# Routed experts: gathered rows transposed by DMAs that ScalarE issues, expert weights and residual rows loaded in single pieces

**Profiler page.** How to read it: one execution, slowest core, us unless ns; L and a number is a source line. 1 busy time by engine, 2 the same in 40 slices (tenths; PEclk the granted TensorE clock), 3 DMA queues, 4 the chain that set the end, 5 groups by cost and what they waited for, 6 DMA issues and landing times.

```text
span 1700.1 us, 31243 instructions
## 1 busy us (share of the span) xinstructions
PE 1509.6 (89%) x10681; PEld 970.0 (57%) x10682; DVE 1049.5 (62%) x1886; ACT 645.2 (38%) x1042; POOL 570.9 (34%) x533
## 2 busy tenths in 40 slices
PE   3533999999999999999999999989999999999960
PEld 2111666666666666566666666756666666666640
DVE  7858765776676676486577576645444554443347
ACT  3125433433443443442442342334343443333315
POOL 2232314224234233232332322410334434434428
PEclk9776999999999999999999999989999999999995
DMA  8004105204204203302312311352356556565595
GB/s 360 23 0 129 34 26 107 65 30 101 72 18 100 76 26 90 87 22 67 104 30 59 97 50 41 88 172 83 62 133 137 112 100 151 129 130 119 114 268 198
DMA packets 134811, 162.06 MB, mean 95 GB/s; under 512 B 81328, under 2 KB 81328, under 8 KB 133168
## 3 DMA queue, kind: packets, MB, share of 16 engines
q1 hardware_dynamic: 115776, 118.87, 23.7%
q0 software_dynamic: 18928, 41.76, 12.2%
HBM read 91.32 MB, written 53.54 MB: 85 GB/s over the span
## 4 chain that ended last, share of the span: by engine, by line
PE 69%; DVE 17%; issue 5%; DMA 4%; ACT 2%; POOL 1%; SPq 1%; POOLq 0%; DVEq 0%; ACTq 0%
PE bank L1076 15%; PE bank L1078 15%; PE bank L1077 15%; PE bank L1508 7%; PE bank L1510 7%; PE bank L1509 7%; DVE work L884 2%; DMA work<-xn_rows,tok 2%; DVE work L867 2%; PE bank L1518 2%; DVE work L772 2%; DVE expert_w L759 1%; PE bank L1546 1%; DVE bn_st L1479 1%; DVE expert_w L790 1%
## 5 line engine op out<-in xcount | busy, mean ns | idle before, releaser
L1076 PE MATMUL bank<-work,expert_w 128*128 128x256 f16 (+1 forms) x1792 | 535.8, 299 | 50.7 <-DMA work<-work 20.2
L1077 PE MATMUL bank<-work,expert_w 128*128 128x256 f16 (+1 forms) x1792 | 535.2, 299 | 0.0
L1078 PE MATMUL bank<-work,expert_w 128*128 128x256 f16 (+1 forms) x1792 | 534.8, 298 | 0.0
L1508 PE MATMUL bank<-expert_w,work 128*128 (+1 forms) x781 | 258.8, 331 | 3.4 <-issue 2.2
L1510 PE MATMUL bank<-expert_w,work 128*128 (+1 forms) x781 | 258.5, 331 | 0.0
L1509 PE MATMUL bank<-expert_w,work 128*128 (+1 forms) x781 | 258.5, 331 | 0.0
L1076 PEld LDWEIGHTS bank<-work,expert_w 128*128 128x128 f16 x1792 | 176.7, 99 | 133.1 <-issue 36.4
L1077 PEld LDWEIGHTS bank<-work,expert_w 128*128 128x128 f16 x1792 | 176.7, 99 | 78.9 <-issue 5.0
L1078 PEld LDWEIGHTS bank<-work,expert_w 128*128 128x128 f16 x1792 | 176.7, 99 | 65.1 <-issue 5.8
L1334 POOL DMA_INDIRECT ffn_rows<-work,tok x71 | 113.7, 1602 | 259.3 <-DVE work L1455 220.3
L718 ACT ACTIVATE expert_w<-bank,w_inv 128x256 f32<-128x256 f32 x176 | 82.5, 469 | 189.8 <-PE bank L1078 189.7
(11 more groups left out here) (200 smaller groups left out, 2302.2 us busy)
## 6 DMA issues: line engine op xcount, KB each, us to landing
expert_w<-w_gate_up_in SPq DMA_DIRECT2D x32, 352.0 KB, 3.1
work<-w_gate_up_in SPq DMA_DIRECT2D x8, 1408.0 KB, 6.7
work<-x_in SPq DMA_DIRECT2D x8, 1024.0 KB, 6.5
x_rows<-work SPq DMA_DIRECT2D x8, 1024.0 KB, 4.3
xn_rows<-work SPq DMA_DIRECT2D x8, 1024.0 KB, 7.3
ffn_rows<-expert_w SPq DMA_DIRECT2D x32, 256.0 KB, 2.1
expert_w<-ffn_rows SPq DMA_DIRECT2D x8, 1024.0 KB, 8.4
expert_w<-w_down_main_in SPq DMA_DIRECT2D x16, 256.0 KB, 2.6
```

The costliest lines, as they stand in the source:

```text
L1076: nc.tensor.matmul(bank, left[0], right[0], start=first, stop=False)
L1077: nc.tensor.matmul(bank, left[0], right[1], start=False, stop=False)
L1078: return nc.tensor.matmul(bank, left[1], right[0], start=False, stop=last)
L1508: nc.tensor.matmul(bank, left[0], right[0], start=first, stop=False)
```

**Starting point.**

| | before |
|---|---|
| median of 3 runs | 1709.44 us (1706.55 to 1710.0) |
| the profiled execution: time, span | 1701.88 us, 1700.1 us |
| PE busy | 1509.6 us, 89% |
| DVE busy | 1049.5 us, 62% |
| ACT busy | 645.2 us, 38% |
| POOL busy | 570.9 us, 34% |
| share of PE in the chain that ended last | 69% |
| DMA queue q1 (hardware), q0 (software) | 23.7%, 12.2% of 16 engines' span |

**Task.**

```python
def block(x):
    x = x + layernorm(attention(layernorm(x)))
    return x + layernorm(moe(layernorm(x)))

def moe(x):                      # x: tokens x 512
    shared = (silu(x @ sh_gate_w.T) * (x @ sh_up_w.T)) @ sh_down_w.T
    probs = softmax(x @ router_weight.T)
    top_v, top_i = top_k(probs, 2)
    combine = (one_hot(top_i, 8) * (top_v / top_v.sum(-1))[..., None]).sum(1)
    for e in range(8):
        gate, up = split(x @ gate_up_proj[e].T, [352])
        out = out + (silu(gate) * up @ down_proj[e].T) * combine[:, e:e + 1]
    return out + sigmoid(x @ shared_gate_w.T) * shared
```

**Patch.** The transposes by TensorE and the copy by ScalarE go. ScalarE issues one transposing DMA a tile, from `xg` to `xgT`, two tiles ahead, with one semaphore for each of the two `xgT` buffers; the first two are issued during the last group of the shared expert. SyncE loads the next expert's weights in seven pieces, one a tile, each into its part of the same buffer once that part has been split. The last eight residual rows' loads wait for the end of the second expert, a number that VectorE writes (`second_end`), in place of tiles 64 and 65, and are issued one a tile.

```diff
@@ act_program
+                    if (name, k) == ("sh", 19) and isinstance(n, int) and n == GROUPS:
+                        for r in range(2):
+                            act.wait_ge(s_xg[r], 16)
+                            act.dma_start(xgT[r], xg[r], transpose=True).then_inc(s_xt[r], 16)
@@ complete
+                nc.vector.tensor_copy(second_end_i[:], ends[:, 1:2])
@@ sync_program
+            def load_piece(e, q):
+                o, size_q, rows = PIECES[q]
+                sp.dma_start(stage[1][0:rows, o:o + size_q], piece_of(e, q)).then_inc(s_ld[1], 16)
@@ sync_experts
             with sp.Fori(0, SPLIT_ROUNDS - 1) as m:
-                tokens(m, 0, ROUND - 2)
-                sp.wait_ge(s_elo, m * NP + (EARLY + 1) * NP)
-                alone(sp, "sp")
-                load_expert(m + EARLY + 1, 1)
-                tokens(m, ROUND - 2, ROUND)
+                tokens(m, 0, 1)
+                e = sp.value_load(order_i[0:1, bass.ds(m + EARLY + 1, 1)], min_val=0, max_val=EXPERTS - 1)
+                for q in range(NP):
+                    tokens(m, q + 1, q + 2)
+                    sp.wait_ge(s_elo, m * NP + (EARLY * NP + q + 1))
+                    alone(sp, "sp")
+                    load_piece(e, q)
...
-            tokens(whole, 0, SLOT_TILES - AHEAD - whole * ROUND)
-
+            tokens(whole, 0, 1)
+            second_end = sp.value_load(second_end_i[0:1, 0:1], min_val=1, max_val=2 * TOK_TILES)
+            sp.wait_ge(s_ey, second_end)
+            alone(sp, "sp")
             for u in range(ROUND):
-                sp.wait_ge(s_ey, 2 * TOK_TILES + u // 4)
                 x2_load(1, 1, u)
+                if u + 1 < SLOT_TILES - AHEAD - whole * ROUND:
+                    tokens(whole, u + 1, u + 2)
@@ pool_experts (step)
-                    pool.wait_ge(s_xt, j + XG_AHEAD - XG_RING + 1)
+                    pool.wait_ge(s_xt[u % 2], scatters_of(j, u) + 16)
@@ act_experts
-            def x_out(j, r):
-                act.wait_ge(s_xt, j + 1)
-                nc.scalar.activation(xgT[r], chunked(bX[:].bitcast(F16), 2 * KC), ACT.Copy).then_inc(s_xo, 1)
+            def x_transpose(j, u, loads):
+                act.wait_ge(s_xg[u % XG_RING], loads * 16 + 16)
+                act.wait_ge(s_eu, j - 1)
+                alone(act, "act")
+                act.dma_start(xgT[u % 2], xg[u % XG_RING], transpose=True).then_inc(s_xt[u % 2], 16)
...
             def step(j, u):
-                if is_before(j, LAST):
-                    x_out(j + 1, (u + 1) % 2)
                 silu(j, u % 2)
                 h_high(j, u % 2)
+                if is_before(j, LAST - 1):
+                    x_transpose(j + 2, u + 2, (j + 2) // XG_RING if isinstance(j, int) else ring_of(u + 2))
@@ tensor_experts
-            def x_transpose(j, r, loads):
-                pe.wait_ge(s_xg[r], loads * 16 + 16)
-                if not isinstance(j, int) or j:
-                    pe.wait_ge(s_xo, j)
-                for c in range(2 * KC):
-                    last = nc.tensor.transpose(bX[:].bitcast(F16)[:, c * P:(c + 1) * P], xg[r][:, c * P:(c + 1) * P], ident16[:])
-                last.then_inc(s_xt, 1)
...
-                pe.wait_ge(s_xo, j + 1)
+                pe.wait_ge(s_xt[u % 2], scatters_of(j, u) + 16)
...
             def step(j, u):
-                if is_before(j, LAST):
-                    x_transpose(j + 1, (u + 1) % XG_RING, (j + 1) // XG_RING if isinstance(j, int) else ring_of(u + 1))
-                gate_up(j, u % 2, lambda: h_transpose(j - 1, (u + 1) % 2))
+                gate_up(j, u, lambda: h_transpose(j - 1, (u + 1) % 2))
                 e_down(j - 1, (u + 1) % 2)
```

More of the change, by code:

```diff
@@ L301, in build_program @@
         held_by_last, tiles_g = sb("held_by_last", [P, GROUPS]), sb("tiles_g", [P, 2, GROUPS])
+        second_end_i = sb("second_end", [P, 1], I32)
         complete_i = sb("complete_at", [P, 2, GROUPS], I32)
@@ L500, in sync_program @@
             body(GROUPS, 0, STEPS, TAIL_ORDER)
-            return load_expert, load_tokens
+            return load_piece, load_tokens
         def pool_constants(pool):
@@ L659, in hidden_high, with split_high @@
                 nc.scalar.activation(sh_hp[r][0], sh_h[r], ACT.Copy).then_inc(s_hh, 1)
-            def split_high(k, r, loads, p):
+            def split_high(k, r, loaded, p):
                 if p == 0:
                     act.wait_ge(s_sc, 4)
-                    act.wait_ge(s_ld[r], loads * 48 + 48)
+                    act.wait_ge(s_ld[r], loaded)
                 hi, _, src = expert_piece(k, r, p)
@@ L722, in body @@
                     if name == "split":
-                        split_high(k // NP, k // NP % 2, k // NP // 2, k % NP)
+                        split_high(k // NP, k // NP % 2, k // NP // 2 * 48 + 48, k % NP)
             x_split(0, xn[0])
@@ L1195, in build_program @@
         s_xg = [sem(f"xg_in{r}") for r in range(XG_RING)]
-        s_xt, s_xo = sem("xg_T"), sem("xg_T_out")
+        s_xt = [sem(f"xg_T{r}") for r in range(2)]
         s_eg, s_eu, s_esg, s_eh = sem("e_gate"), sem("e_up"), sem("e_silu"), sem("e_hidden")
@@ L1212, in build_program, with steps @@
         SPLITS = {2: [0], 3: [1], 4: [2], 5: [3], 6: [4], 7: [5, 6]}
-        def steps(fori, step, split):
+        def steps(fori, step, split, loop_round=None):
             with fori(0, SPLIT_ROUNDS) as m:
+                if loop_round:
+                    loop_round[0] = m
                 for u in range(ROUND):
@@ L1239, in is_before, with sync_experts @@
             return not isinstance(j, int) or j < end
-        def sync_experts(sp, load_expert, load_tokens):
+        def sync_experts(sp, load_piece, load_tokens):
             sp.wait_ge(s_dn, GROUPS * UNITS)
@@ L1358, in pool_experts @@
                 gather(t, t, 0)
-            pool.wait_ge(s_xt, 1)
+            pool.wait_ge(s_xt[0], 16)
             gather(0, XG_RING, 0)
@@ L1395, in act_experts, with ring_of @@
             act.sem_inc(s_eyo, 2)
-            def x_out(j, r):
-                act.wait_ge(s_xt, j + 1)
-                nc.scalar.activation(xgT[r], chunked(bX[:].bitcast(F16), 2 * KC), ACT.Copy).then_inc(s_xo, 1)
+            def ring_of(ahead):
+                return loop_round[0] * (ROUND // XG_RING) + ahead // XG_RING
+            def x_transpose(j, u, loads):
[3 more added lines that the diff above has]
+                act.dma_start(xgT[u % 2], xg[u % XG_RING], transpose=True).then_inc(s_xt[u % 2], 16)
             def silu(j, r):
@@ L1417, in split @@
                     act.wait_ge(s_ffn, 1)
[L1418 to L1424, removed]
+                split_high(m + EARLY, 1, m * (NP * 16) + 96, p)
+            loop_round = [0]
+            step(0, 0)
+            steps(act.Fori, step, split, loop_round)
         def act_final(act):
@@ L1524, in weights_of, with gate_up @@
                 return k, lambda rows, at_w, n: ew16[0:rows, bass.ds(k * (2 * EXP) + at_w, n)]
-            def gate_up(j, r, between=lambda: None):
+            def gate_up(j, u, between=lambda: None):
+                r = u % 2
                 k, w = weights_of(j)
                 pe.wait_ge(s_elo, k * NP + NP)
-                pe.wait_ge(s_xo, j + 1)
+                pe.wait_ge(s_xt[u % 2], scatters_of(j, u) + 16)
                 if not isinstance(j, int) or j:
@@ L1560, in step @@
             def step(j, u):
-                if is_before(j, LAST):
-                    x_transpose(j + 1, (u + 1) % XG_RING, (j + 1) // XG_RING if isinstance(j, int) else ring_of(u + 1))
-                gate_up(j, u % 2, lambda: h_transpose(j - 1, (u + 1) % 2))
+                gate_up(j, u, lambda: h_transpose(j - 1, (u + 1) % 2))
                 e_down(j - 1, (u + 1) % 2)
-            def ring_of(ahead):
-                return loop_round[0] * (ROUND // XG_RING) + ahead // XG_RING
-            loop_round = [0]
             pe.wait_ge(s_planned, 1)
             pe.wait_ge(s_so, TOK_TILES + HT_TILES)
-            x_transpose(0, 0, 0)
-            x_transpose(1, 1, 0)
             gate_up(0, 0)
             with pe.Fori(0, ROUNDS) as m:
-                loop_round[0] = m
                 for u in range(ROUND):
```

**Forecast.** The prediction took TensorE to set the pace of the expert stage. From 1709.4 us it took 32 for transposes and 3 at the stage's start, and added 3 for stalls: 1677 us, range 1667 to 1700.

**Outcome.** The edit saved 1.7% of the run time.

| | before | after |
|---|---|---|
| median, 4 runs each | 1707.99 us | 1679.3 us (1675.07 to 1681.55) |
| ratio, 95% interval | | 0.9831 (0.9804 to 0.9858) |
| profiled execution: time, span | 1701.88, 1700.1 us | 1680.67, 1678.9 us |

The kernel is 1.7% faster, some 29 us. From the page of the kernel after: span, busy time by engine, the granted clock and the DMA share in 40 slices, the queues, and the chain that ended last.

A forecast was written before the change was run, and what follows sets the result against it.

The forecast's parts named there:

- The mechanism: Expert stage: TensorE sets the pace, busy for 450.11 of 455 us, and the chain of waits stays on it.
- main term: Expert tiles: eight transposes of gathered rows leave TensorE, 0.45 us of 6.30 us a tile, 32 us over 71 tiles.
- keeps the bursts short: Weight loads in the expert stage: loading piece by piece shortens the bursts that would hold up a transpose; no price given.
- Landing time: Transposing DMA for tile j+2: may take 6.4 us from issue to use; had landed in 3.3 us, at most 7.6.
- The way to a slower kernel: Expert tiles: transposes land late, usually at 8 us, making a tile 6.65 us and the kernel 1734 us; slower had chance 0.12.
- Residual rows: Residual loads in the expert stage: issuing them earlier spreads traffic and moves nothing on the chain by itself.
- Stalls: Expert stage: TensorE stalls at single tiles, some 3 us in all.
- DMA share: Expert stage: with 1.36 us of all engines per transposing DMA, 5.0 of 5.85 us a tile, share 0.85; it fits.
- Start of the stage: Start of expert stage: ScalarE's copy (1.03 us), two sets of transposes and gaps leave the chain, about 3 us off.
- ScalarE has room: ScalarE in the expert stage: a DMA issue of 1.25 us replaces the copy of 1.03 us.

**Why the prediction was right, and which of its terms missed.**

The forecast was 1677 us in 1667 to 1700, and 1679.3 was measured. The mechanism was right, and its main term too (8 transposes a tile off TensorE, forecast 32 us, 31 by the tiles). That the time came within 3 us is in part luck: the smaller terms missed one after another, nearly all towards a smaller gain. The profiled executions differ by 21.2 us, 11 less than the 32 forecast, and only the medians differ by 28.7, as the profiled execution of the kernel before was 6 us below its median. Where those 7 us lie isn't shown.

- **Main cause.** TensorE set the pace of the expert tiles, and the change takes eight transposes a tile, 0.445 us, off it: tiles went from 6.31 to 5.86 us. With eight transposes (of a constant) a tile put back on TensorE, and all else as changed, tiles took 6.31 us and the kernel 1704.3 us, against 1679.3.
- **The condition.** The prediction gave the loads in pieces half a sentence ("keeps the bursts short") and no price. They are what lets the gain appear: with the transposing DMAs alone and the loads as before, the kernel took 1728.9 us, 20 more than before; with the loads in pieces alone 1704.6; with both 1679.3. Apart the two sum to +15 us, together they are -29. Behind 2 MB of weights a transposing DMA landed some 13 us after its issue, where TensorE wants it after 7, so each of four bursts cost 7.4 to 10.9 us. Whether the pieces help by being spread over time or by their smaller packets (2816 bytes against 11264) isn't shown.
- **Landing time.** The forecast allowed 6.4 us from issue to use (its own 7.8 less 1.3 give 6.5; 7.0 by the trace), against landings of 3.3 us, at most 7.6, read where the engines were less busy. In the changed kernel the landing took about 4.5 us in the median and 9.0 at most. The way to a slower kernel that it named, late landings, is the one that the kernel with the transposing DMAs and the loads as before shows; it was priced as a steady 8 us at each tile, and came as 13 us at five.
- **Residual rows.** That the earlier residual rows "spread traffic and move nothing on the chain by themselves" was wrong once the transposes go by DMA: with weights in bursts, bunching the last eight residual loads too cost one wait of 12.5 us near the end, and 1728.9 against 1717.6 us by the medians.
- **Stalls.** The forecast had 3 us. The changed kernel has 11.4 us above 5.86 us a tile, the kernel before 4.8 above 6.31, so 6.6 more. Most are at three tiles while residual rows are loaded; with nearly all of those loads left out, 3.5 us remained.
- **DMA share.** Forecast 0.85, measured 0.89. A transposing DMA takes 1.70 us of all engines in this stage, not 1.36, and that is all of the miss: the other transfers filled 0.57 x 455 = 259 us before, and 0.89 x 430 - 71 x 1.70 = 262 us after.
- **Start of the stage.** Forecast 3 us off; the gap fell by 1.6. The 3 us also counted the first two sets of transposes, which the 71 x 0.45 us held already (0.9 us twice). By the chain TensorE now waits 1.4 us for VectorE's last copies of the shared expert, where the transposes stood before. Behind the gap a further 0.9 us went to products at 0.29 us in place of 0.15, twelve in place of six: half of full speed, the lower of the two levels of 1.2 and 2.4 GHz. The Trainium skill, "TensorE: Matmul & The Clock Gate", section "What's actually happening", says that the lower clock is the default and that activity releases it. The trace agrees: in the kernel with the transposing DMAs and the loads as before, the granted clock was 1.00 before a wait of 6.05 us and 0.50 in the 3 us behind it.
- **ScalarE has room.** Right: an issue took 1.25 us as in SyncE's rows. Over the stage ScalarE was busy for 102 of 430 us, and 71 issues take 89 more. The room ends soon: with each row transposed by two DMAs the second issue took 2.1 us in the median, TensorE waited for ScalarE's hidden values, and the kernel took 1735.6 us.
- **The tail** was not priced. It took 56.5 us, before 54.9: GpSimd's first work of the tail starts 14.3 us after TensorE's last product, before 12.7 us. Whether the change has a part in that was not tried.

**What to carry to other kernels.**

Work that moves from the engine that sets the pace to the DMA engines is paid for in landing time, and here the longest landings, behind the largest bursts, decided and not the mean share: list every large load that can stand ahead of the new DMA, and cut it into pieces first. Such a pair of changes must be timed together, since here one alone lost 20 us and the other alone gave 5. The slack to compare with is from issue to use (here 7 us), and a slightly longer tile buys it: in the changed kernel with eight transposes put back, at 6.31 us a tile, no transposing DMA was late. Count the issues too: each took ScalarE 1.25 us.

**What the runs showed of the hardware.**

- A transposing DMA of 256 KB that landed in 3.3 us in an earlier stage took some 13 us behind 2 MB of weights, and again behind eight residual loads of 256 KB (13.1 and 13.6 us from issue to use).
- A second transposing DMA issued by ScalarE right behind a first took 2.1 us to issue in the median and up to 3.8, the first 1.26.
- A DMA share near 1 did not stop the tiles: with each row transposed twice, at 1.06, most tiles took 5.86 us. In the kernel with the transposing DMAs and the loads as before, in the wait near the end, the share was 1.25 at only 112 GB/s, so the share is no measure of bytes moved or of the room that is left.
- After an idle time of 6.05 us TensorE's granted clock was 0.50, and the tile behind lost 1.9 us beyond the wait.
